# Attention with three score buffers, one bank per other use, and projections in 64-column tiles

**Trace summary.** One profiled execution on the slowest core, in us unless ns is written; L12 is line 12 of the kernel. 1 busy time (PEld: TensorE's weight loads), 2 busy tenths in 40 slices (PEclk: granted clock), 3 DMA queues, 4 the chain that ended last, 5 costly groups with the idle time before them and its releaser, 6 DMA issues.

```text
span 1014.6 us, 24284 instructions; the slowest of 8 cores (1008.0 to 1014.6 us)
## 1 busy us (share of the span) xinstructions
PE 895.1 (88%) x7904; PEld 459.8 (45%) x7904; DVE 758.3 (75%) x1413; ACT 761.4 (75%) x938; POOL 159.4 (16%) x223
## 2 busy tenths in 40 slices
PE   1578899999999989999998998999778777899997
PEld 1466555454455545545554554555222222344442
DVE  5596688888888888898889898888879796411213
ACT  2376798889989998998999899899744552466673
POOL 2011212201211120130112023011300000390000
PEclk9999999999999999999999999999799997999999
DMA  9964400301030031003003101501994024202113
GB/s 222 214 218 109 53 12 13 43 12 23 12 43 12 12 44 22 13 12 43 12 12 43 22 13 21 86 13 17 240 203 82 22 42 104 42 1 84 63 63 125
DMA packets 92280, 61.97 MB, mean 61 GB/s; under 512 B 77056, under 2 KB 82304, under 8 KB 91904
## 3 DMA queue, kind: packets, MB, share of 16 engines
q1 hardware_dynamic: 60080, 45.74, 16.6%
q0 software_dynamic: 31792, 13.63, 11.4%
q10 hardware_dynamic: 288, 1.05, 0.4%
HBM read 53.07 MB, written 8.39 MB: 61 GB/s over the span
## 4 chain that ended last, share of the span: by engine, by line
PE 62%; ACT 12%; issue 11%; DVE 10%; DMA 3%; DVEq 1%; ACTq 0%; POOL 0%; SPq 0%; POOLq 0%
PE ps L339 39%; PE ps L340 23%; ACT pool_e L626 8%; DMA pool_w<-W_attn 3%; ACT pool_e L628 3%; DVE stats L729 2%; DVE pool_e L791 2%; ACT pool_kv L591 1%; DVE pool_w L791 1%; DVE pool_e L740 1%; DVE pool_e L812 1%; DVE pool_kv L760 1%; DVE pool_kt L851 1%; ACT pool_q L594 0%; PE ps L405 0%
## 5 line engine op out<-in xcount | busy, mean ns | idle before, releaser
L626 ACT ACTIVATE pool_e<-ps 128x1024 bf16<-128x1024 f32 x544 | 529.9, 1028 | 113.9 <-PE ps L340 95.9
L812 DVE TENSOR_SCALAR pool_e<-pool_e 128x1024 bf16<-128x1024 bf16 x512 | 223.6, 441 | 76.0 <-ACT pool_e L626 74.6
L339 PE MATMUL ps<-pool_w,pool_l 128*128 128x256 bf16 x2048 | 261.2, 277 | 11.3 <-DMA pool_w<-W_attn 11.3
L791 DVE TENSOR_TENSOR pool_e<-pool_e 128x1024 bf16<-128x1024 bf16 x341 | 237.7, 701 | 0.4
L339 PEld LDWEIGHTS ps<-pool_w,pool_l 128*128 128x128 bf16 x2048 | 188.2, 99 | 72.6 <-issue 49.1
L340 PE MATMUL ps<-pool_q,pool_kt 64*128 64x512 bf16 (+3 forms) x1472 | 182.6, 328 | 34.9 <-ACT pool_e L626 17.9
L688 POOL TENSOR_TENSOR msum<-msum 128x65 f32<-128x65 f32 x120 | 50.2, 418 | 578.2 <-DVE msum L717 564.1
L340 PEld LDWEIGHTS ps<-pool_q,pool_kt 64*128 64x128 bf16 x1472 | 59.7, 94 | 160.2 <-issue 151.8
L340 PE MATMUL ps<-pool_e,pool_kv 128*64 128x512 bf16 (+2 forms) x992 | 123.5, 337 | 7.3 <-DVE pool_e L791 6.9
L791 DVE TENSOR_TENSOR pool_w<-pool_e 128x1024 bf16<-128x1024 bf16 x171 | 119.1, 699 | 0.1
L646 ACT ACTIVATE pool_q<-ps,b_sb 128x512 bf16<-128x512 f32 x128 | 87.6, 687 | 39.1 <-PE ps L339 39.0
(11 more groups left out here) (95 smaller groups left out, 675.2 us busy)
## 6 DMA issues: line engine op xcount, KB each, us to landing
pool_av<-x_nat SPq DMA_DIRECT2D x16, 1024.0 KB, 6.0
pool_w<-W_attn POOLq DMA_DIRECT2D x24, 256.0 KB, 5.8
y<-pool_kv SPq DMA_DIRECT2D x6, 512.0 KB, 2.8
pool_l<-x_nat SPq DMA_DIRECT2D x4, 512.0 KB, 7.4
pool_l<-V POOLq DMA_DIRECT2D x2, 1024.0 KB, 33.1
pool_l<-U POOLq DMA_DIRECT2D x2, 1024.0 KB, 49.9
pool_kv<-x_nat SPq DMA_DIRECT2D x4, 512.0 KB, 17.2
y<-pool_l SPq DMA_DIRECT2D x4, 512.0 KB, 2.9
```

Source lines behind the costliest of these rows:

```text
L339: return tensor.matmul(o, l, r, skip_group_check=True, start=st, stop=sp)
L626: j = scalar.activation(eb[N % 4], S, AF.Relu)
L791: vector.tensor_mul(gb[N % 6], eb[N % 4], eb[N % 4]).then_inc(s_g, 1)
L812: vector.tensor_scalar(e, e, G_LIN / 2, None, ALU.add).then_inc(s_sh, 1)
```

**Old kernel.**

- time, median of 3 runs: 1017.84 us (1017.16 to 1019.13)
- the profiled execution: its own time: 1016.22 us
- its span, slowest core (all cores): 1014.6 us (1008.0 to 1014.6)
- busy in the span: PE 895.1, ACT 761.4, DVE 758.3, POOL 159.4 us
- chain of work that ended last: PE 62%, ACT 12%, issue 11%, DVE 10%

**Reference program.**

```python
x = x + attn(layernorm(x))
x = x + ffn(layernorm(x))

def attn(x):                                   # W_attn 1024x3072, W_proj 1024x1024
    q, k, v = split(x @ W_attn)                # 16 heads of 64
    att = causal_mask(q @ k.T / 8)             # -inf above the diagonal
    att = polymax(att)                         # s > 0: (s*s + 1) / 1000; -100 <= s <= 0: (1 - s/100) / 1000; else 0
    return (att @ v) @ W_proj

def ffn(x):                                    # rank 256, width 4096
    return gelu(x @ U1 @ V1 + b1) @ U2 @ V2 + b2
```

**Modification.** In pairs 0 to 6 the scores have three buffers (banks 0 to 5), the output one bank (6) and the units one bank (7); units of pair 0, made ahead of the steps, keep two, and pair 7 keeps its layout. Each batch has one whole unit, none in batch 1: kv units of one or two tiles (26 to a pair where there were 16), so 33 units where there were 23. kv and q units and, in pair 7, W_proj and the FFN's first product are split into two halves of 64 columns. Where a group of steps ends at an even step, its last value product is moved ahead of the unit, and DVE empties the output bank earlier in its order.

```diff
+    for g, sizes in enumerate(((1, 2, 1, 1, 2, 1), (1, 1, 2, 1, 1, 1, 1), (1, 1, 2, 1, 1, 1, 1), (1, 2, 1, 1, 2, 1))):
+        for n in sizes:
+            out.append(("kv", t, n))
+            t += n
+        out.append(("q", g, 0))
         if g:
-            out.append(("m", g - 1, 11))
+            out.append(("m", g - 1, 0))
...
+def unit_of_batch(b):
+
+    return {0: 0, 1: None}.get(b, b - 1)
...
         def unit_bank(U):
-            return 6 + U % 2
+            return 6 + U % 2 if U < NU else 7
 
         def av_bank(G):
-            return 4 + G % 2
+            return 6 if G < 4 * (NP - 1) else 4 + G % 2
+
+        def score_bank(N):
+            return 2 * (N % 3) if N < NS * (NP - 1) else 2 * (N % 2)
...
-                    if U >= 2:
+                    if U > NU:
+                        wait_evacuated(U - 1)
+                    elif U >= 2:
                         wait_evacuated(U - 2)
...
-                                j = mm(bank(bk, a * 256, a * 256 + 256), lnx_t[:, dc, t, :], wkv[b][:, dc, :],
-                                       dc == 0, dc == DC - 1)
+                                for h in range(2):
+                                    j = mm(ps[h * 64:(h + 1) * 64, bk * 512 + a * 256: bk * 512 + a * 256 + 256],
+                                           lnx_t[:, dc, t, h * 64:(h + 1) * 64], wkv[b][:, dc, :],
+                                           dc == 0, dc == DC - 1, (0, h * 64))
...
-                            j = mm(bank(bk), wq[b][:, dc, :], lnx_t[:, dc, 8 * i + 1:8 * i + 8:2, :],
-                                   dc == 0, dc == DC - 1)
+                            for h in range(2):
+                                j = mm(ps[h * 64:(h + 1) * 64, bk * 512:(bk + 1) * 512],
+                                       wq[b][:, dc, h * 64:(h + 1) * 64], lnx_t[:, dc, 8 * i + 1:8 * i + 8:2, :],
+                                       dc == 0, dc == DC - 1, (0, h * 64))
...
-                if N >= 2:
+                if N >= NS * (NP - 1):
                     tensor.wait_ge(s_e, N - 1)
+                elif N >= 3:
+                    tensor.wait_ge(s_e, N - 2)
...
-                if s["first"] and G >= 2:
+                if s["first"] and 0 < G < 4 * (NP - 1):
+                    tensor.wait_ge(s_ave, G)
+                elif s["first"] and G > 4 * (NP - 1) + 1:
                     tensor.wait_ge(s_ave, G - 1)
...
-                    if gen is not None:
-                        done = issue(gen, done, fill_goal(n + 1))
-                        if n == NS - 2:
-                            for _ in gen:
-                                pass
+                crossing = 4 <= N < NS * (NP - 1) + 4 and STEPS[(N - 4) % NS]["last"]
+                if crossing:
+                    attend(N - 4)
+                if N < NS * (NP - 1) and unit_of_batch(n // 2) is not None:
+                    next(gen)
...
                 if N >= 4:
-                    attend(N - 4)
+                    if not crossing:
+                        attend(N - 4)
                     attend(N - 3)
...
-                if p + 1 < NP and n % 2 == 1:
-                    for u in units_of_step(n - 1) + units_of_step(n):
-                        evacuate((p + 1) * NU + u)
+                if p + 1 < NP and n % 2 == 0 and n:
+                    evacuate((p + 1) * NU + n // 2 - 1)
```

More of the change, by code:

```diff
@@ L56, in pair_units @@
 def pair_units():
[L58 to L61, removed]
+    out, t = [], 0
+    for g, sizes in enumerate(((1, 2, 1, 1, 2, 1), (1, 1, 2, 1, 1, 1, 1), (1, 1, 2, 1, 1, 1, 1), (1, 2, 1, 1, 2, 1))):
[3 more added lines that the diff above has]
+        out.append(("q", g, 0))
         if g:
-            out.append(("m", g - 1, 11))
+            out.append(("m", g - 1, 0))
     return out
@@ L70 @@
 NU = len(UNITS)
-SHARE = [sum(w for _, _, w in UNITS[:u + 1]) for u in range(NU)]
-FILL_STEPS = 63
 ON_ACT = ("kv", "q")
@@ L106, with last_tile, unit_of_tile @@
 FFN_PE.update({(c, 3 + 6 * t): ("v", 4 * (c - 1) + t) for c in range(1, 4) for t in range(4)})
[L109 to L117, removed]
+def last_tile(u):
+    kind, i, n = UNITS[u]
+    return {"kv": i + n - 1, "q": 8 * i + 7, "m": 2 * M_OWN[i % NM][1] - 2}[kind]
+def unit_of_batch(b):
+    return {0: 0, 1: None}.get(b, b - 1)
+def unit_of_tile(t):
+    return next(u for u, (kind, i, n) in enumerate(UNITS) if kind == "kv" and i <= t < i + n)
 def units_of_kv(k):
-    first = UNITS.index(("kv", k, 16))
-    end = UNITS.index(("kv", k + 1, 16)) if k < 15 else NU
-    return list(range(first, end))
+    need = [max(last_tile(v) for v in range(u + 1)) for u in range(NU)]
+    return [u for u in range(NU) if need[u] // 2 == k]
 def evac_count(U, on_act):
@@ L309, in _ @@
                 for g in range(4):
-                    sync.wait_ge(s_ua, evac_count(p * NU + UNITS.index(("kv", 4 * g + 3, 16)), True))
+                    sync.wait_ge(s_ua, evac_count(p * NU + unit_of_tile(8 * g + 7), True))
                     sync.dma_start_transpose(out=kT[b][:, 1024 * g:1024 * (g + 1)].rearrange("p (t c) -> p t c", c=128),
@@ L351, in prepare @@
                 tensor.wait_ge(s_wb[b], 48 * (p // 2 + 1))
-                for u, (kind, i, _) in enumerate(UNITS):
+                for u, (kind, i, size) in enumerate(UNITS):
                     U = p * NU + u
                     bk = unit_bank(U)
-                    if U >= 2:
+                    if U > NU:
+                        wait_evacuated(U - 1)
+                    elif U >= 2:
                         wait_evacuated(U - 2)
                     if kind == "kv":
-                        for a in range(2):
-                            t = 2 * i + a
+                        for a in range(size):
+                            t = i + a
                             if p == 0:
@@ L362, in prepare @@
                             for dc in range(DC):
-                                j = mm(bank(bk, a * 256, a * 256 + 256), lnx_t[:, dc, t, :], wkv[b][:, dc, :],
-                                       dc == 0, dc == DC - 1)
-                                if a == 1 and dc == DC - 1:
+                                for h in range(2):
+                                    j = mm(ps[h * 64:(h + 1) * 64, bk * 512 + a * 256: bk * 512 + a * 256 + 256],
+                                           lnx_t[:, dc, t, h * 64:(h + 1) * 64], wkv[b][:, dc, :],
+                                           dc == 0, dc == DC - 1, (0, h * 64))
+                                if a == size - 1 and dc == DC - 1:
                                     j.then_inc(s_un, 1)
-                                yield 1
                     elif kind == "q":
                         for dc in range(DC):
-                            j = mm(bank(bk), wq[b][:, dc, :], lnx_t[:, dc, 8 * i + 1:8 * i + 8:2, :],
-                                   dc == 0, dc == DC - 1)
+                            for h in range(2):
+                                j = mm(ps[h * 64:(h + 1) * 64, bk * 512:(bk + 1) * 512],
+                                       wq[b][:, dc, h * 64:(h + 1) * 64], lnx_t[:, dc, 8 * i + 1:8 * i + 8:2, :],
+                                       dc == 0, dc == DC - 1, (0, h * 64))
                             if dc == DC - 1:
                                 j.then_inc(s_un, 1)
-                            yield 2
                     else:
@@ L377, in prepare @@
                         tiles = [t for j in range(j0, j1) for t in ((2 * j - 1, 2 * j) if j else (0,))]
-                        tensor.wait_ge(s_ua, evac_count(p * NU + UNITS.index(("kv", tiles[-1] // 2, 16)), True))
+                        tensor.wait_ge(s_ua, evac_count(p * NU + unit_of_tile(tiles[-1]), True))
                         for n, t in enumerate(tiles):
@@ L389, in prepare @@
                                 j.then_inc(s_un, 1)
[L390 to L395, removed]
+                    yield u
             tensor.wait_ge(s_const, 64)
-            gen, done = prepare(0), 0
+            gen = prepare(0)
             for k in range(16):
@@ L408, in _ @@
                 if k >= 1:
-                    done = issue(gen, done, SHARE[units_of_kv(k - 1)[-1]])
-            done = issue(gen, done, SHARE[-1])
+                    for _ in units_of_kv(k - 1):
+                        next(gen)
             for _ in gen:
@@ L416, in qk @@
                 b = p % 2
-                if N >= 2:
+                if N >= NS * (NP - 1):
                     tensor.wait_ge(s_e, N - 1)
+                elif N >= 3:
+                    tensor.wait_ge(s_e, N - 2)
                 for kt, q0, n, o in s["pieces"]:
                     for h in range(2):
-                        j = mm(bank(2 * (N % 2) + h, o, o + n), kT[b][h * 64:(h + 1) * 64, kt * 128:(kt + 1) * 128],
+                        j = mm(bank(score_bank(N) + h, o, o + n), kT[b][h * 64:(h + 1) * 64, kt * 128:(kt + 1) * 128],
                                qT[b][h * 64:(h + 1) * 64, s["c"] * 512 + q0: s["c"] * 512 + q0 + n],
```

(74 more changed lines are left out.)

**Predicted.** PE would fall to about 79 us a pair and ACT, at 81, become the bound; with waits a pair takes about 84. The sum 1017.8 - 22 - 2 was given as 993, lowered to 991 for possibly smaller stalls; range 972 to 1010.

**Outcome.** Run time went up by 5.1%.

The changed kernel takes 1069.94 us (median of 4 runs, 1068.27 to 1071.11) against 1017.5 us for the kernel before (median of 4 too): a ratio of 1.0513, 95% interval 1.0492 to 1.0535, slower by 52 us. Three stages tell where that arose. The first Relu of the scores starts at 107.8 us instead of 105.4; the last starts at 901.2 instead of 848.0; the first Gelu of the FFN at 929.8 instead of 876.2. So the time is lost between the first and the last step. The first of the three m copies of a pair comes at 154.90 us and six pairs later at 722.34, before at 147.71 and 671.63: a pair takes 94.57 us instead of 87.32, 7.25 more, 50.8 us in seven pairs.

A forecast was written before the change was run, and what follows sets the result against it.

The forecast's parts named there:

- PE is the fullest engine and bounds a pair: Pairs 0 to 6 before the change: PE has 82.5 us of work a pair, ACT 79.2, DVE 76.3.
- One change of the array's shape less, 0.12 us a batch: PE, units and value products sharing one shape: 0.12 us saved in about 30 of 34 batches, 3.6 us a pair.
- Halves keep the full pace: PE, products in 64-column halves: should run at full pace, as value products already run side by side.
- The named way to the slow side: PE, halves not side by side at full pace: 7.7 us more a pair, about 1045 us; slower had chance 0.09.
- ACT gains 1.9 us a pair and becomes the bound: ACT, emptying 6 units of 607 ns and 20 of 400 instead of 16 of 607: 1.9 us more, 81 a pair.
- The single unit bank leaves ACT waiting 0.26 us in ten batches, 2.6 us a pair: ACT in pairs 0 to 6: single unit bank and coarse units cost some 0.26 us in about ten batches.
- The third score buffer takes away PE's waits at diagonal steps: Scores: PE and ACT may drift another step apart, removing most of PE's diagonal waits; no separate size given.
- The sum: Whole kernel: 1017.8 less 22 in seven pairs and 2 for pair 7, given as 993, then 991.

**Why the prediction was wrong.**

The forecast was 991 us with a range of 972 to 1010, faster with a chance of 0.87; the kernel took 1069.9 us.

The main cause of the slowdown is that in pairs 0 to 6 PE waits for DVE to empty the single unit bank and the single output bank, where it waited for neither before. In the changed kernel PE stands 43.0 us for the m copy, in which DVE takes the sums of k times v out of the unit bank (20 times, three to a pair, 1.91 to 2.45 us each), and 27.8 us for the emptying of the output bank (22 times, 0.92 to 1.81 us each but for one of 0.27 in pair 7). Moving the m copy two steps earlier in DVE's order took the kernel from 1069.9 to 1033.2 us. Emptying the output ahead of the diagonal operations as well brought it to 1021.4 us, no different from the kernel before (ratio 1.0008, 0.9981 to 1.0036). Nothing else of the change was touched in these two kernels.

The mechanism of the forecast failed, and not only its number. Step by step:

- "PE is the fullest engine and bounds a pair": half right. It was the fullest, but in a batch with an emptying ACT's own order took 2.41 us with no idle time, as long as PE's batch. The mean over 100 us (ACT 90.87 before) hid this, since it includes batches without an emptying.
- "One change of the array's shape less, 0.12 us a batch": right mechanism, size off. With the halves alone a unit of eleven products took 1.22 instead of 1.30 us, 0.08 saved. The kernel gained 8.4 us (1009.5 us), not the 25 that 3.6 us a pair would give. At 0.08 us it would still be 17; the rest is put down to ACT, which had no idle time in batches with an emptying, but no run tested that by itself.
- "Halves keep the full pace": right. Thirty-two halves took 1.74 us in a fully clocked stretch (445.17 to 446.91), 0.109 us a pair of halves, and the eleven full products 0.11 to 0.12 each. The named way to the slow side, halves that don't run side by side, did not happen: with full products put back the changed kernel took 1080.9 us in one execution, more and not less.
- "ACT gains 1.9 us a pair and becomes the bound": its emptying of kv units did grow as estimated, from 77.7 to 95.3 us in eight preparations, 2.2 us each, but it did not bound; it sat idle 90.2 us for PE ahead of the emptyings, from 22.5.
- "The single unit bank leaves ACT waiting 0.26 us in ten batches, 2.6 us a pair": this is the step that failed. The price is put on ACT, and the two kinds of emptying that DVE does have no term in the sum. There PE is the one that waits, 2.1 us three times and 0.9 to 1.5 us three times, about 10 us a pair by the trace.
- "The third score buffer takes away PE's waits at diagonal steps": true for the ordinary Relus (PE's waits for them 4.2 us in 11, from 17.9 in 38), hardly for the second Relu of a diagonal step (12.3 us in 18, from 13.4 in 29). The buffer and the banks were priced apart; by the timeline they act together, as the same freedom lets PE come to a single bank before DVE does, but no run separates them.
- The clock was not priced. After 11 of the 20 waits for the m copy PE ran three to four microseconds at half rate; the mean grant in 325 to 625 us was 0.97, and 1.00 with the m copy moved. At two levels of 1.0 and 0.5 a mean of 0.97 is 6% of the time at the low one, an estimate of 2.8 us a pair, or some 19 us in seven pairs if all of it is on the path. Then up to half of the 36.8 us that the moved copy gave back is clock. It follows from the waits and went with them, but it is a large part of their price.
- The sum: 1017.8 less 22 less 2 is 993.8 and not 993, which changes nothing here.

The sum by pairs: 87.32 before; 1.9 less by halves; 94.57 measured. The moved m copy takes 5.43 of that away, the moved emptying of the output another 1.79, which gives 87.35. What stands between that and the 85.39 of halves alone is 2 us a pair; two waits for the output bank (1.23 and 0.92 us a pair in the kernel with both moves) are as large, and uneven units with the banks of before cost 2.6 to 2.9, so the split of this rest stays open. Three score buffers with two output banks and a unit bank weren't tried, since eight banks don't hold them.

**What to carry to other kernels.**

When a buffer is taken from one use and given to another, follow every engine that empties the poorer one, in its own order: the price is not the length of the copy (0.49 us here) but the time until that engine reaches it (waits of 1.91 to 2.45 us). A deeper buffer elsewhere can make that wait longer, because the producer runs further ahead; here that is argued and not shown. A copy out of a single bank belongs in its engine's order right after the work it needs, ahead of steps that the producer has already run past. And when three engines are busy 87 to 95% of a stretch, as here, read the limit from one batch of each engine's order, not from busy shares.

**What the runs showed of the hardware.**

The granted clock of PE fell after 11 of the 20 standstills of 1.91 to 2.45 us in the changed kernel. Its stretches (PE, PEld, DVE, ACT, POOL busy, then the grant) show PE idle from the end of its scores at 437.4 to 439.6, then a grant of 0.70 and 0.50 for some four microseconds, and full rate after:

```profile
437.00:439.60 2.60, 0.40 (x4) 0.16 (x5) 2.60 (x7) 1.72 (x2) 0.00 (x1) 1.00 0.00 0
439.60:442.00 2.40, 2.40 (x24) 1.14 (x24) 0.79 (x2) 1.19 (x2) 1.92 (x4) 0.70 0.00 0
442.00:444.00 2.00, 2.00 (x20) 1.42 (x18) 1.79 (x4) 1.13 (x2) 1.62 (x2) 0.50 0.03 8
444.00:446.00 2.00, 2.00 (x28) 1.13 (x26) 0.55 (x1) 1.36 (x3) 0.59 (x2) 1.00 0.02 4
...
487.00:489.40 2.40, 0.35 (x8) 0.17 (x8) 2.40 (x7) 2.40 (x4) 0.00 (x0) 1.00 0.00 0
489.40:491.00 1.60, 1.55 (x22) 1.16 (x24) 1.60 (x4) 1.07 (x2) 1.49 (x1) 1.00 0.00 0
```

A like standstill at 487 to 489.4 was followed by no drop. So a wait of some 2.1 us cost either itself or, as in the first case, about 1.6 us more: the sixteen halves at 442.37 took 1.67 us to the value products, and 0.90 us in the next such unit at full rate. In the run with the m copy moved, with waits of at most 1.80 us in these pairs, the grant was 1.00 from 120 to 730 us.

A wait of 2 us is not needed for such a drop. With the halves alone PE made short pieces of work for some four microseconds, with waits of at most 0.53 us between them, and the grant fell all the same; the kernel before did so once in its pairs too (0.51 from 192.2 to 195.5 us):

```profile
446.00:450.60 4.60, 3.22 (x24) 1.19 (x24) 4.60 (x9) 4.26 (x6) 2.98 (x6) 0.97 0.02 5
450.60:454.00 3.40, 3.40 (x32) 2.22 (x30) 3.40 (x8) 2.60 (x3) 3.34 (x5) 0.54 0.03 1
```

In the changed kernel the sixteen halves took 0.209 us a pair at the low level and 0.11 at the high one, the two levels of 1.2 and 2.4 GHz.
